# Waits carried by instructions on three engines of a two-layer decoder kernel

## What was changed

In the lists of VectorE, ScalarE and GpSimd, each call's last wait is attached to the first instruction of its work with `_wait_ge` and no longer stands as an instruction of its own. An instruction carries one wait; where a call has two or three, the others stay separate ahead of it. In some calls the order of the waits is swapped (`normalize`: the wait on `ln_rstd` is now the carried one, the wait on `hid_ps` in `tree_relu` too). TensorE's and the DMA queue's waits, all semaphores, all counts, all work and the order of the calls are as before. The core of the diff, one example of each kind:

```diff
             def ln_stats(h, w):
-                if w == 2:
-                    dve.wait_ge(moe_acc[h], G * E)
-                else:
-                    own(h)
                 for b in range(G):
                     i = V.bn_stats(ln_st[h][:, b, :], cols(ln_r[h], b))
+                    if b == 0 and w == 2:
+                        i._wait_ge(moe_acc[h], G * E)
+                    elif b == 0:
+                        i._wait_ge(dve_step[h], steps[h])
                 step(h, i)
...
             def normalize(h, w):
-                dve.wait_ge(ln_rstd[h], w + 1)
                 dve.wait_ge(ln_var[h], w + 1)
                 own(h)
                 dst = (x1, x2, x3, x4, x5, xo)[w][h]
                 for b in range(G):
-                    V.tensor_scalar(cols(dst, b), cols(ln_r[h], b), ln_mv[h][:, b, 0:1], ln_rs[h][:, b, :],
-                                    ALU.subtract, ALU.mult).then_inc(ln_out[h], 1)
+                    i = V.tensor_scalar(cols(dst, b), cols(ln_r[h], b), ln_mv[h][:, b, 0:1], ln_rs[h][:, b, :],
+                                    ALU.subtract, ALU.mult)
+                    if b == 0:
+                        i._wait_ge(ln_rstd[h], w + 1)
+                    i.then_inc(ln_out[h], 1)
...
             def tree_relu(h, k):
-                dve.wait_ge(hid_ps[h], k + 1)
                 if k >= 4:
                     dve.wait_ge(hid_used[h], k - 3)
-                V.tensor_scalar(hid[h][k % 4], P[h][k % 2][:, 0:T], fb1[:, k:k + 1], 0.0, ALU.add, ALU.max).then_inc(hid_dve[h], 1)
+                V.tensor_scalar(hid[h][k % 4], P[h][k % 2][:, 0:T], fb1[:, k:k + 1], 0.0, ALU.add, ALU.max)._wait_ge(hid_ps[h], k + 1).then_inc(hid_dve[h], 1)
 
             def tree_values(h):
-                dve.wait_ge(hid_used[h], NK)
-                V.tensor_copy(tv[h][:], P[h][3][:, 0:T]).then_inc(tree_dve[h], 1)
+                V.tensor_copy(tv[h][:], P[h][3][:, 0:T])._wait_ge(hid_used[h], NK).then_inc(tree_dve[h], 1)
...
             def moe_combine(h, e):
...
-                    if k == 0:
+                    if k == 0 and e > 0:
                         dve.wait_ge(moe_out_ps[h], part4 * G + b + 1)
+                    i = V.scalar_tensor_tensor(acc, cols(bank, k), gates[h][:, b, e:e + 1], cols(x2[h], b) if e == 0 else acc,
+                                               ALU.mult, ALU.add)
                     if e > 0:
-                        dve.wait_ge(moe_acc[h], G * (e - 1) + b + 1)
-                    V.scalar_tensor_tensor(acc, cols(bank, k), gates[h][:, b, e:e + 1], cols(x2[h], b) if e == 0 else acc,
-                                           ALU.mult, ALU.add).then_inc(moe_acc[h], 1)
+                        i._wait_ge(moe_acc[h], G * (e - 1) + b + 1)
+                    else:
+                        i._wait_ge(moe_out_ps[h], b + 1)
+                    i.then_inc(moe_acc[h], 1)
...
             def ln_exp(h):
-                own(h)
-                A(ln_rs[h][:], ln_rs[h][:], ACT.Exp, scale=-0.5).then_inc(ln_rstd[h], 1)
+                A(ln_rs[h][:], ln_rs[h][:], ACT.Exp, scale=-0.5)._wait_ge(act_step[h], steps[h]).then_inc(ln_rstd[h], 1)
...
             def ssm_hc(h, u):
                 if u == 0:
                     pool.wait_ge(bc_sb[h], 1)
-                pool.wait_ge(hs_ready[h], u + 1)
                 Q.tensor_tensor(by_seq(hs[h][u % STATES], T), by_seq(hs[h][u % STATES], T),
-                                bc[h][:, T:2 * T].unsqueeze(1).to_broadcast([128, 2, T]), ALU.mult).then_inc(hc_pool[h], 1)
+                                bc[h][:, T:2 * T].unsqueeze(1).to_broadcast([128, 2, T]), ALU.mult)._wait_ge(hs_ready[h], u + 1).then_inc(hc_pool[h], 1)
```

More of the change, by code:

```diff
@@ L627, in split_b2 @@
                 dve.wait_ge(pack_in["mlp"], 16)
[L628 to L635, removed]
+                step(0, V.tensor_copy(b2parts[0:LEAVES], fb2)._wait_ge(zeros_set, 2))
+                step(0, V.tensor_tensor(b2rest[:], fb2, b2parts[0:LEAVES], ALU.subtract)._wait_ge(dve_step[0], steps[0]))
+                step(0, V.tensor_copy(b2mid[:], b2rest[:])._wait_ge(dve_step[0], steps[0]))
+                V.tensor_copy(b2parts[32:32 + LEAVES], b2mid[:])._wait_ge(dve_step[0], steps[0])
                 V.tensor_tensor(b2parts[64:64 + LEAVES], b2rest[:], b2mid[:], ALU.subtract).then_inc(b2_ready, 1)
             def lanes():
-                dve.wait_ge(pack_in["attn_in"], 16)
-                V.tensor_reduce(group[:], ident.rearrange("p (g w) -> p g w", g=HQ), AX_X, ALU.add)
+                V.tensor_reduce(group[:], ident.rearrange("p (g w) -> p g w", g=HQ), AX_X, ALU.add)._wait_ge(pack_in["attn_in"], 16)
                 V.tensor_reduce(lane[:], ident.rearrange("p (g d) -> p d g", d=DG), AX_X, ALU.add).then_inc(scan_dve, 1)
             def scan_rates():
-                dve.wait_ge(arate_ready, 1)
                 V.tensor_scalar(arep[:].rearrange("p (n d) -> p n d", d=DG), arate[:].unsqueeze(2).to_broadcast([D, NS, DG]),
-                                -1.0, None, ALU.mult).then_inc(scan_dve, 1)
+                                -1.0, None, ALU.mult)._wait_ge(arate_ready, 1).then_inc(scan_dve, 1)
                 step(0, V.tensor_scalar(fnb_neg[:], fnb, -1.0, None, ALU.mult))
@@ L688, in attn0_sin @@
                     last = V.tensor_tensor(po[:, :, :, i], pair[:, :, :, 1 - i], ps[:, :, i].unsqueeze(1).to_broadcast([128, G, D]), ALU.mult)
+                    if i == 0:
+                        last._wait_ge(attn0_dve[h], DV_QKV + G)
                 step(h, last)
@@ L692, in attn0_rot @@
                 own(h)
-                dve.wait_ge(rope_cos[h], 1)
-                V.tensor_tensor(rot[h], rot[h], rot_sin[h], ALU.add).then_inc(attn0_dve[h], 1)
+                V.tensor_tensor(rot[h], rot[h], rot_sin[h], ALU.add)._wait_ge(rope_cos[h], 1).then_inc(attn0_dve[h], 1)
             def attn0_mask(h):
-                dve.wait_ge(attn0_ps[h], PS_VK)
-                V.tensor_tensor(by_seq(vkm[h][:]), by_seq(P[h][3][:, 0:T]), each(headmask), ALU.mult).then_inc(attn0_dve[h], 1)
+                V.tensor_tensor(by_seq(vkm[h][:]), by_seq(P[h][3][:, 0:T]), each(headmask), ALU.mult)._wait_ge(attn0_ps[h], PS_VK).then_inc(attn0_dve[h], 1)
             def attn0_sum(h):
-                dve.wait_ge(attn0_ps[h], PS_OUT)
                 dve.wait_ge(residual[h], 1)
-                step(h, V.tensor_tensor(ln_r[h][:], P[h][2][:, 0:T], xin[h][:], ALU.add))
+                step(h, V.tensor_tensor(ln_r[h][:], P[h][2][:, 0:T], xin[h][:], ALU.add)._wait_ge(attn0_ps[h], PS_OUT))
             def ctx_values(h):
                 dve.wait_ge(zeros_set, 1)
-                dve.wait_ge(ctx_ps[h], CP_HV)
                 for b in range(G):
@@ L712, in ctx_values @@
                                         xbv.rearrange("p (c j d) -> p c j d", c=4, d=HD), ALU.add)
+                    if b == 0:
+                        i._wait_ge(ctx_ps[h], CP_HV)
                 i.then_inc(attn0_dve[h], 1)
@@ L722, in q_rows @@
                     i = V.tensor_scalar(qrow[h][rows, r, :], P[h][1][rows, 0:T], HD ** -0.5, bqs[rows, 0:1], ALU.mult, ALU.add)
+                    if r == 2:
+                        i._wait_ge(hq_ps[h], 1)
                 i.then_inc(q_rows_set[h], 1)
             def score_max(h, u):
-                dve.wait_ge(s_ps[h], u + 1)
-                step(h, V.tensor_reduce(mx[h][:, HQ * u:HQ * (u + 1)], by_seq(P[h][2 + u % 2][:]), AX_X, ALU.max))
+                step(h, V.tensor_reduce(mx[h][:, HQ * u:HQ * (u + 1)], by_seq(P[h][2 + u % 2][:]), AX_X, ALU.max)._wait_ge(s_ps[h], u + 1))
             def score_shift(h, u):
-                own(h)
                 if u >= 3:
@@ L733, in score_shift @@
                 V.tensor_tensor(shifted[u % 3][h], by_seq(P[h][2 + u % 2][:]),
-                                mx[h][:, HQ * u:HQ * (u + 1)].unsqueeze(2).to_broadcast([128, HQ, S]), ALU.subtract).then_inc(s_shift[h], 1)
+                                mx[h][:, HQ * u:HQ * (u + 1)].unsqueeze(2).to_broadcast([128, HQ, S]), ALU.subtract)._wait_ge(dve_step[h], steps[h]).then_inc(s_shift[h], 1)
             def heads_out(h):
-                dve.wait_ge(den_inv[h], 1)
-                V.tensor_tensor(attnT[h][:], P[h][0][:, 0:T], rden[h][:], ALU.mult).then_inc(attn_T[h], 1)
+                V.tensor_tensor(attnT[h][:], P[h][0][:, 0:T], rden[h][:], ALU.mult)._wait_ge(den_inv[h], 1).then_inc(attn_T[h], 1)
@@ L750, in moe_top @@
             def moe_top(h):
-                dve.wait_ge(lg_ps[h], 1)
                 for b in range(G):
                     i = V.max(top[h][:, b, :], P[h][1][:, b * E:(b + 1) * E])
+                    if b == 0:
+                        i._wait_ge(lg_ps[h], 1)
                 i.then_inc(top_val[h], 1)
             def moe_index(h):
-                dve.wait_ge(top_val[h], 1)
                 for b in range(G):
                     i = V.max_index(topi[h][:, b, :], top[h][:, b, :], P[h][1][:, b * E:(b + 1) * E])
+                    if b == 0:
+                        i._wait_ge(top_val[h], 1)
```

(80 more changed lines are left out.)

117 lines of the change are left out of this document (35 added, 82 removed).

## The program it belongs to

```python
x = _layernorm(x + _L0_attn_ref(x, ...))        # rope, 16 heads, scores without softmax
x = _layernorm(x + _L0_xattn_ref(x, ctx, ...))  # 16 heads with softmax, then an MLP 128-256-128
x = _layernorm(x + _L0_ffn_ref(x, ...))         # 8 experts, top 2, linear inside
x = _layernorm(x + _L1_attn_ref(x, ...))        # selective scan, 16 states per channel
x = _layernorm(x + _L1_xattn_ref(x, ctx, ...))  # one head, softmax over 128
x = _layernorm(x + _L1_ffn_ref(x, ...))         # three trees of 16 leaves give q, k, v; attention
```

## The kernel as it stood

| what | value |
| --- | --- |
| time, median of 3 runs | 200.71 us (200.26 to 200.75) |
| span of the profiled execution, slowest core | 181.1 us |
| spans of all cores | 179.9 to 181.1 us |
| instructions in the profile | 3757 |
| TensorE busy | 161.4 us, 89% |
| VectorE busy | 107.8 us, 60%, 278 instructions |
| ScalarE busy | 65.4 us, 36%, 168 instructions |
| GpSimd busy | 35.0 us, 19%, 44 instructions |
| granted TensorE clock, cores | 0.982 to 0.994 |

### One profiled run, no edit

How to read it: one execution, slowest core, us unless ns; L and a number is a source line. 1 busy time by engine, 2 the same in 40 slices (tenths; PEclk the granted TensorE clock), 3 DMA queues, 4 the chain that set the end, 5 groups by cost and what they waited for, 6 DMA issues and landing times.

```text
span 181.1 us, 3757 instructions; the slowest of 8 cores (179.9 to 181.1 us)
## 1 busy us (share of the span) xinstructions
PE 161.4 (89%) x1128; PEld 122.7 (68%) x1128; DVE 107.8 (60%) x278; ACT 65.4 (36%) x168; POOL 35.0 (19%) x44
## 2 busy tenths in 40 slices
PE   6888899999998997899589678999999999999950
PEld 6767777677685555687435557877788787888840
DVE  0068538756787798578977765968444423235332
ACT  0212432545225724655211345533234532134311
POOL 8225480000003000065620100755010000000000
PEclk9999999999999999999978999999999999999996
DMA  5899999940000000000000000000000000001001
GB/s 63 258 312 327 337 311 380 326 157 0 4 0 0 2 4 0 4 0 2 0 2 4 2 0 0 4 2 0 0 4 0 0 4 2 0 0 33 2 0 29
DMA packets 2771, 11.64 MB, mean 64 GB/s; under 512 B 224, under 2 KB 1248, under 8 KB 2112
## 3 DMA queue, kind: packets, MB, share of 16 engines
q1 hardware_dynamic: 2752, 11.40, 20.1%
HBM read 11.13 MB, written 0.26 MB: 63 GB/s over the span
## 4 chain that ended last, share of the span: by engine, by line
PE 74%; DVE 10%; issue 7%; ACT 4%; DMA 3%; DVEq 1%; SPq 0%; ACTq 0%
PE bank L517 11%; PE bank L535 8%; PE bank L339 7%; PE bank L442 7%; PE bank L383 4%; PE bank L543 4%; PE bank L347 4%; PE bank L412 3%; PE bank L523 3%; DMA pack_attn_in<-in_attn_in 3%; DVE experts L836 2%; PE bank L457 2%; PE bank L359 2%; PE bank L264 2%; PE bank L494 1%
## 5 line engine op out<-in xcount | busy, mean ns | idle before, releaser
L517 PE MATMUL bank<-xT,trees 128*128 128x256 f32 x96 | 28.5, 380 | 0.0
L1195 POOL TENSOR_TENSOR experts<-experts,pt 128x512 f32<-128x512 f32 x14 | 17.6, 1268 | 40.0 <-DVE experts L836 39.8
L881 DVE TENSOR_SCALAR experts<-bank,pack_scan 128x256 f32<-128x256 f32 x24 | 11.5, 481 | 21.5 <-PE bank L523 21.4
L1100 ACT ACTIVATE experts<-bank,pack_scan 128x256 f32<-128x256 f32 x24 | 11.3, 473 | 28.4 <-PE bank L523 28.4
L836 DVE TENSOR_TENSOR_SCAN experts<-experts,bank 128x512 f32<-128x512 f32 x16 | 19.0, 1207 | 2.9 <-ACT experts L1074 2.7
L535 PE MATMUL bank<-experts,trees 128*128 128x256 f32 x64 | 19.8, 391 | 0.0
L517 PEld LDWEIGHTS bank<-xT,trees 128*128 128x128 f32 x96 | 17.1, 191 | 1.9
L339 PE MATMUL bank<-kblk,qrow 128*128 128x512 f32 x32 | 16.7, 608 | 0.1
L442 PE MATMUL bank<-pt,adecs 128*128 128x256 f32 x64 | 16.0, 385 | 0.7 <-DVE pt L816 0.7
L998 ACT ACTIVATE pt<-bank 128x512 f32<-128x512 f32 x16 | 9.5, 594 | 14.2 <-PE bank L347 9.1
L727 DVE TENSOR_REDUCE mx<-bank 128x4 f32<-128x512 f32 x16 | 11.0, 688 | 5.8 <-PE bank L339 5.7
(11 more groups left out here) (183 smaller groups left out, 268.1 us busy)
## 6 DMA issues: line engine op xcount, KB each, us to landing
experts<-in_experts SPq DMA_DIRECT2D x2, 2048.0 KB, 19.1
trees<-in_trees SPq DMA_DIRECT2D x1, 3072.0 KB, 32.0
pack_bits<-in_bits SPq DMA_DIRECT2D x1, 864.0 KB, 24.1
pack_heads<-in_heads SPq DMA_DIRECT2D x1, 643.5 KB, 9.3
pack_attn_mix<-in_attn_mix SPq DMA_DIRECT2D x1, 640.0 KB, 7.5
pack_mlp<-in_mlp SPq DMA_DIRECT2D x1, 521.0 KB, 11.2
pack_scan<-in_scan SPq DMA_DIRECT2D x1, 333.5 KB, 22.1
xin<-in_x SPq DMA_DIRECT2D x2, 128.0 KB, 4.0
```

Source lines behind the costliest of these rows:

```text
L517: MM(P[h][k % 2][:, 0:T], fw1[:, f, c, :], xT[h][:], start=True, stop=False)
L881: V.tensor_scalar(hid[h][k % 4], P[h][k % 2][:, 0:T], fb1[:, k:k + 1], 0.0, ALU.add, ALU.max).then_inc(hid_dve[h], 1)
L1100: A(hid[h][k % 4], P[h][k % 2][:, 0:T], ACT.Relu, bias=fb1[:, k:k + 1]).then_inc(hid_act[h], 1)
L1195: Q.tensor_tensor(by_seq(hs[h][u % STATES], T), by_seq(hs[h][u % STATES], T), bc[h][:, T:2 * T].unsqueeze(1).to_broadcast([128, 2, T]), AL ...
```

## Timing with the edit

The kernel now needs 1.3% less time.

| what | before | after |
| --- | --- | --- |
| time, median of 4 runs each | 200.51 us (200.26 to 200.75) | 197.97 us (197.49 to 198.44) |
| ratio after to before | | 0.987, 95% interval 0.9824 to 0.9916 |
| span of the profiled execution, slowest core | 181.1 us | 196.4 us |
| time of the profiled execution | see below | 197.95 us |
| granted TensorE clock of the cores in it | 0.982 to 0.994 | 0.833 to 0.839 |

The account below looks back on a forecast made before the run. TensorE was taken as the limit over most of the span, dependent VectorE and ScalarE chains elsewhere and at the end. About 43 waits at 0.06 us gave 2.6 us, taken as 2.4 us: 198.3 us, range 196.8 to 200.2 us.

Parts of the forecast that it names:

- The price of a wait: At each handoff on the chain, a carried wait leaves the first 0.03 us and removes about 0.06 us.
- The tail: After the last matrix work, seven to nine of the removed waits are certain to count, 0.5 us.
- such waits off the sum: Of 55 chain waits, a dozen taken off: staying separate in calls with several, or hiding a DMA or satisfied wait.
- The sum of 2.6 us: On the chain that ended last, about 43 waits removed at 0.06 us each, 2.6 us.
- TensorE absorbs what comes early: Where TensorE is fully busy, its fixed order makes early arrivals give nothing; gains outside the tail can be partly absorbed.
- the 0.2 us taken off: From 2.6 us to 2.4 us, for absorption or another release becoming last, against chains off the recorded one getting shorter.
- The way to the other side: Carried handoffs no cheaper, lower TensorE clock costs 1 us: 201.7 us; slower by over 0.3% given 0.06.
- The fall of the clock: TensorE's granted clock, already 0.91 between 80 and 100 us, drops for another 2 us at half speed, costing 1 us.

## Afterwards

### Why the prediction was right in its time, and where it was wrong

The main cause of the measured 2.54 us (200.51 to 197.97 us, ratio 0.987) is the price of a separate wait instruction on VectorE, 0.07 us at each handoff where the path goes through VectorE. With VectorE's list changed alone the kernel took 197.8 us in the median, with ScalarE's and GpSimd's alone 200.4 us against 200.1 us before. A part of it, about a third by cores at a granted clock of 0.84, comes from the order: where a call has several waits, the one that is released last now stands last. With that order alone and all waits separate two cores took 197.3 and 197.6 us where before had 198.5 us in the mean, which is one run and so only roughly sized. That the time came out near the forecast (2.4 us foretold, 2.54 us measured) is in part luck, as the third point below shows.

Point by point:

- **The price of a wait was foretold at 0.06 us.** It is 0.07 us: in the tail the handoff went from 0.09 to 0.02 us, since part of the issue ahead of the wait went too. With every wait issued twice, the last stretch (from the last copy to the last normalize) grew from 4.19 to 4.70 us, 0.064 us for each of eight. The mechanism was right. The Trainium skill, "Perfetto Trace Analysis", section "Per-engine timelines", describes what would explain it: an instruction of VectorE or ScalarE is put into a wait queue and the sequencer goes on to decode, while an instruction of the sequencer alone holds it during its wait. This case's traces agree, with 0.02 us left between the releasing end and the start where the wait is carried, and a recorded wait of 0.02 us with 0.04 us of issue behind it ahead of the work where it is separate.
- **The tail was to give 0.5 us.** It gave 0.74 us (5.78 to 5.04 us). Eight handoffs at 0.067 us are the 0.5 us. The missing part is three satisfied waits at the two handoffs of this stretch that had two or three: the last normalize took 0.24 us from ScalarE's end to its start, 0.09 us with only the order changed, and 0.03 us after. The prediction took such waits off the sum, as staying separate. They do stay, but ahead of the late event, where they cost nothing. This step failed: the order of the waits was priced at nothing and is worth 1.8 us at a clock of 0.99, by the kernel with the order alone.
- **The sum of 2.6 us, read from the trace of before.** This is the step that failed outright. The sum took 43 waits at 0.06 us from the chain that ended last. That trace was of an execution with the clock at 0.99, a time of about 182.6 us, and the prediction set its durations against a time of 200.7 us, which belongs to cores at 0.84; the 19.6 us between the span and the time was put down to what lies around the span, which is 1.5 us. At the clock of the trace the change wins 6.0 us per core (180.0 to 174.0 us), 2.3 times the sum. Of that, 43 waits at 0.07 us are 3.0 us and the order 1.8 us; the other 1.2 us is not laid to any rows here, and chains beside the recorded one may hold it. At the clock of the timed runs only 3.1 us per core are left (198.5 to 195.4 us). So two errors met: the sum was too small by half for its clock, and at the low clock the same change is worth half as much.
- **TensorE absorbs what comes early.** Right, and larger than the 0.2 us taken off. At 0.84 TensorE was busy for 19.88 and 20.00 us in the stretches from 20 to 60 us, and between the 39th and the 67th us adding VectorE's changed list won nothing; 0.7 us were won before that, 1.4 us from there to the 123rd us, then nearly nothing until the last matmul. At 0.99 TensorE was busy for only 16.7 to 17.9 us of 20 in the stretches from 60 to 100 us of before, and the gain had reached 4.7 us by the 113th us (cores without a fall of the clock to half speed).
- **The way to the other side.** That a carried wait costs the front end as much as a separate one was wrong by the chain's rows (0.09 to 0.02 us). The fall of the clock that it named, to 0.91 from 80 to 100 us, did not grow: the cores of after at the high clock show 1.00 there. But the clock is not out of it. Six of 16 traced cores of after fell to half speed at 15 us, which cost 1.0 us at the low clock, and 64 of 80 cores of after were at 0.81 to 0.84 against 32 of 168 of before. Both levels occur in both kernels, so the comparison by cores stands; whether the change brings more cores to the low one is open.

Issuing every wait twice cost 8.1 us at the low clock where taking one per call away won 2.5 us. The two are not symmetric: 544 waits were added and 392 taken away, taking away stops paying once TensorE is full, and adding moved the chain that ended last onto VectorE's waits (201 on it against 42 in before) and lowered the clock in places.

What was not tried: carrying TensorE's own waits. Its chain rows still show 0.14 us of issue between VectorE's end and the next matmul, before and after.

### What to carry to other kernels

Where short dependent steps of VectorE or ScalarE stand on the path, let the instruction carry the wait, and put the event that comes last last; it is 0.07 us for each wait that stands behind or at the late event. Count only the stretches in which TensorE has idle time, and check first that the trace and the times belong to the same clock: the span and the time of one execution differed by 1.5 us here, so a gap of 19.6 us meant two different executions.

### What the runs showed of the hardware

- Cores of one die held different clocks in one execution: cores 0 and 1 at 0.984 and 0.992 with spans of 175.7 and 173.6 us, cores 2 and 3 at 0.835 with 195.3 and 195.4 us. In a low stretch the rows show 0.81, which is neither of TensorE's two levels of 1.2 and 2.4 GHz. On the slowest core of after it begins within the stretch from 10 to 15 us, whose mean is 0.91, behind 5 us in which TensorE was busy for 4.95 us; the 5 in the fourth slice of that page is the fall to half speed, and the clock is 1.00 again from 175 to 180 us. The Trainium skill, "TensorE: Matmul & The Clock Gate", section "Seeing it yourself", tells of a limiter at 13/16 of the clock that takes a whole die; the 0.81 agrees with it, the whole die does not, as pairs of cores fell alone here, and the measurement decides.
- The low clock costs this kernel 18.5 us before (180.0 to 198.5 us) and 21.4 us after (174.0 to 195.4 us): the shorter the handoffs, the more of the span is TensorE's.
- Half speed came early in some cores of the changed kernel: six of 16 traced ones were at 0.50 (1.2 GHz) at 16.5 to 18 us, after TensorE had idled 1.56 to 2.42 us for VectorE up to the 15th us. At the low clock the four of them spanned 196.3 us in the mean, the four beside them in the same execution 195.3 us.
- A wait that is already satisfied still costs VectorE 0.07 us as an instruction of its own: 0.02 us recorded and 0.05 us of issue.
